# First head's attention operands made on the chip, and the q, k and value products moved into the first maxima steps

## The diff under test

The products of q, k and v leave `attention_operands`. For head 0 TensorE multiplies `h_T` by weights whose columns are repeated into the layout of the operand's rows (`w_rows`), ScalarE and VectorE make of each bank the whole value and the rounded upper part with a sign, and a sum of the two is written straight into head 0's operand: one quarter of q and all of k there, the other three quarters of q in `attention`. The q, k and v products of all heads (`FIRST`) are issued two at a time behind each of the first 7 maxima steps, into the banks of `ps_s` and `ps_o`. ScalarE takes them out twice, GpSimd makes the lower parts, SyncE stores them; heads 1 and 2 are loaded behind the negated rows of units 0 and 1. The expert weights and the output weights are loaded at the start of `attention_operands`, where ScalarE also makes the experts' upper parts. The fills of heads 1 and 2 and other work of GpSimd are spread over units 1 to 8, and the bias of z over units 16 to 31. The last gathers and stores of attention are issued in another order.

```diff
+    r = np.arange(P)
+    used = r % TILE_ROWS < ROWS
+    q_lo, k_lo = used & (r % ROWS >= PARTS * HD), used & (r % PARTS == 1)
+    one = (r == ROWS) | (r == ROWS + 1)
+    c["c_rows"] = np.stack([q_lo, 1 - 2 * q_lo, k_lo, 1 - 2 * k_lo, 0 * one, one], axis=1)
...
+    def fill(self, pool, link, b):
+        for op in (self.q[b], self.k[b]):
+            for at in (ROWS, MAX_AT + ROWS):
+                link(pool.memset(op[at:at + TILE_ROWS - ROWS, :].bitcast(F32), 0.0))
+        link(pool.memset(self.k[b][ROWS:ROWS + PARTS, :].bitcast(F32), 1.0))
+        pool.nop().then_inc(self.filled, 1)
...
+    def scalar_turned(self, act, name, b, src):
+        return act.activation(self.turned[b][:, :], src, ACT.Identity, bias=self.sign_bias[name][:, :],
+                              scale=self.sign[name])
+    def vector_turned(self, dve, name, b, src):
+        return dve.tensor_scalar(self.turned[b][:, :], src, self.bias_rows[name], self.sign[name], ALU.add, ALU.mult)
+    def scalar_lo_rows(self, act, name, b, src):
+        return act.activation(self.whole[b][:, :], src, ACT.Identity, bias=self.lo_bias[name][:, :],
+                              scale=self.is_lo[name])
+    def joined(self, eng, dst, b):
+        return eng.tensor_tensor(dst, self.whole[b][:, :], self.turned[b][:, :].bitcast(F32), ALU.add)
...
-    u.stage("h_T", "DDDD")
-    for n in range(CHUNK):
-        u.stage(f"q{n}", "L")
-        u.stage(f"k{n}", "L")
-    u.stage("v", "DDDD")
+    u.stage("h_T", "DADA")
+    u.stage("rows", "LLLLL")
+    items = [("q", 0), ("k", 0), ("k", 1), ("k", 2), ("k", 3)]
...
             for dst, src in loads:
                 sp.dma_start(dst, src).then_inc(loaded, 16)
-            for m, (n, name) in enumerate(names):
-                sp.wait_ge(lo_ready, m + 1)
-                sp.dma_start(scr[name].rearrange("h e a t -> (h e) a t")[:, :, cols(n)], part[name][:, :, cols(n)].bitcast(F32))\
-                  .then_inc(stored, 16)
-            sp.wait_ge(stored, 16 * len(names))
+            sp.wait_ge(rows_loaded, 16)
+            for name in "qk":
+                b = a["b" + name]
+                src = bass.AP(b.tensor, b.offset, [[1, HD], [0, PARTS], [1, 1]])
+                for at in (0, ROWS // 2, MAX_AT, MAX_AT + ROWS // 2):
+                    sp.dma_start(pw.bias_rows[name][at:at + ROWS // 2, :], src, allow_slow_non_contiguous=True)\
+                      .then_inc(bias_loaded, 16)
+            for e in range(2):
+                ew.load(sp, a, e, e, w_loaded[e])
+            for dst, src in ho.loads(a):
+                sp.dma_start(dst, src).then_inc(ho.loaded, 16)
...
+            for name in "qk":
+                link(pool.tensor_tensor(pw.lo_bias[name][:, :], pw.bias_rows[name], pw.is_lo[name], ALU.mult))
+                link(pool.tensor_tensor(pw.sign_bias[name][:, :], pw.bias_rows[name], pw.sign[name], ALU.mult))
+                for at in (0, MAX_AT):
+                    dst = pw.w_rows[name][:, at:at + ROWS].rearrange("p (o e c) -> p o e c", o=PARTS, e=HD)
+                    src = pw.w[name][:, 0:HD].rearrange("p (e c) -> p e c", c=1).to_broadcast([P, HD, PARTS])
+                    for o in range(PARTS):
+                        link(pool.tensor_copy(dst[:, o], src))
+            pool.nop().then_inc(w_ready, 1)
...
             norm_y.scalar_sqrt(act)
+            for e in range(2):
+                act.wait_ge(w_loaded[e], 32)
+                ew.scalar_hi(act, e)
             norm_12.scalar_sqrt(act)
...
+            act.wait_ge(w_ready, 1)
+            for m, (name, n) in enumerate(items):
+                if m >= 3:
+                    act.wait_ge(rows_ready, m - 2)
+                if m % 2 == 0:
+                    act.wait_ge(pe_unit, u.number("rows", m) + 1)
+                    pw.scalar_turned(act, name, m % 3, bank("rows", m)).then_inc(turned_ready, 1)
+                else:
+                    act.wait_ge(turned_ready, m + 1)
+                pw.scalar_lo_rows(act, name, m % 3, bank("rows", m)).then_inc(lo_ready, 1)
...
+            turn(1)
+            join(0)
+            join(1)
+            turn(3)
+            for m in (2, 3, 4):
+                join(m)
...
+            pe.wait_ge(w_ready, 1)
+            for m, (name, n) in enumerate(items):
+                pe.wait_ge(dve_taken, n // 2 + 1)
+                if n:
+                    pe.wait_ge(act_taken, (n + 1) // 2)
+                pe.matmul(bank("rows", m), pw.w_rows[name][:, :], h_T[:, cols(n)], start=True, stop=True)\
+                  .then_inc(pe_unit, 1)
...
+        FIRST = [("rows", 1), ("q", 0), ("v", 0), ("k", 0), ("q", 1), ("k", 1), ("v", 1), ("rows", 2), ("q", 2),
+                 ("k", 2), ("v", 2), ("q", 3), ("k", 3), ("v", 3), ("rows", 3)]
+        PARTED = [(kind, c) for kind, c in FIRST if kind != "v"]
+        STORED = [(kind, c) for kind, c in FIRST if kind in "qk"]
+        BEFORE_ROW = 6
+        def first_bank(i):
+            return ps_o[:, :] if i % 4 == 3 else ps_s[:, i % 4, :]
...
-            for h in range(G):
-                for part in range(3):
-                    load(h, part)
-            for e in range(2):
-                ew.load(sp, a, e, e, w_loaded[e])
-            for dst, src in ho_loads:
-                sp.dma_start(dst, src).then_inc(ho_loaded, 16)
+            for m in range(BEFORE_ROW):
+                store_part(m)
             for u in range(N_UNIT):
                 neg_rows(u)
+                if u == 0:
+                    for m in range(BEFORE_ROW, len(STORED)):
+                        store_part(m)
+                    for b in range(CHUNK):
+                        sp.wait_ge(part_stored[b], 16 * (len(STORED) // CHUNK))
+                if u < G - 1:
+                    for n in range(3):
+                        load(u + 1, n)
                 if u >= 3:
                     gather(u - 3)
                 if u >= 6:
                     store(u - 6)
-                h, part = (u - CHUNK - 1) // CHUNK, (u - CHUNK - 1) % CHUNK
-                if h >= 0 and part < 3 and h + G < NH:
-                    if part == 0:
+                h, n = (u - CHUNK - 1) // CHUNK, (u - CHUNK - 1) % CHUNK
+                if h >= 0 and n < 3 and h + G < NH:
+                    if n == 0:
                         sp.wait_ge(score_ready, (h + 1) * NT * CHUNK)
-                    load(h + G, part)
-            for u in range(N_UNIT - 3, N_UNIT):
-                gather(u)
-                store(u - 3)
-            for u in range(N_UNIT - 3, N_UNIT):
-                store(u)
+                    load(h + G, n)
+            store(N_UNIT - 6)
+            store(N_UNIT - 5)
+            gather(N_UNIT - 3)
+            store(N_UNIT - 4)
+            store(N_UNIT - 3)
+            gather(N_UNIT - 2)
+            store(N_UNIT - 2)
+            gather(N_UNIT - 1)
+            store(N_UNIT - 1)
...
+            def lower_part(m):
+                kind, c = PARTED[m]
+                pool.wait_ge(first_act, m + 1)
+                if kind == "rows":
+                    ins = pw.joined(pool, q_op[0][:, first_cols(c)], m % 3)
+                else:
+                    s = part[STORED.index(PARTED[m]) % CHUNK]
+                    ins = pool.tensor_tensor(s[:, 1, :], pw.whole[m % 3][:, :], s[:, 0, :].bitcast(F32), ALU.subtract)
+                ins.then_inc(first_pool, 1)
+                pool.wait_ge(first_pool, m + 1)
...
+            def beside(u):
+                if u == 0:
+                    for m in range(BEFORE_ROW + 1, len(PARTED)):
+                        lower_part(m)
+                    pool.wait_ge(first_dve, CHUNK)
+                    for h in range(G):
+                        pool.tensor_copy(v_op[h][:, :, 0:HD], vs[:, h, :, :]).then_inc(v_ready, 1)
+                if u in (1, 2):
+                    pool.wait_ge(neg_ready, u + 1)
+                    so.fill(pool, link, u)
+                    pool.wait_ge(so.filled, u)
+                if u in (3, 4):
+                    for i in range(8 * (u - 3), 8 * (u - 2)):
+                        link(pool.tensor_scalar(x1[:, i, :], z[:, i, :], norm_y.shift[:, i:i + 1], None, ALU.add))
+                if u in (5, 6):
+                    for i in range(8 * (u - 5), 8 * (u - 4)):
+                        link(pool.tensor_scalar(z[:, i, :], z[:, i, :], norm_12.scale[:, 0, i:i + 1],
+                                                norm_12.shift[:, 0, i:i + 1], ALU.mult, ALU.add))
+                if u in (7, 8):
+                    ew.pool_lo(pool, u - 7)
+                if NT <= u < 2 * NT:
+                    if u == NT:
+                        pool.wait_ge(ho.loaded, 32)
+                    link(pool.tensor_tensor(z[:, u - NT, :], z[:, u - NT, :], ho.bo[:, :], ALU.add))
+            for m in range(BEFORE_ROW + 1):
+                lower_part(m)
             for u in range(N_UNIT):
                 split_neg(u)
-                if u == 0:
-                    for i in range(NT):
```

(171 more changed lines are left out.)

17 lines of the change are left out of this document (10 added, 7 removed).

## The computation

```python
def _self_attention(x, wq, bq, wk, bk, wv, bv, wo, bo):     # x: (1, 2048, 128), HEAD_DIM = 8, N_HEADS = 16
    b, s, d = x.shape
    q = ((x @ wq + bq) * HEAD_DIM ** (-0.5)).reshape(b, s, N_HEADS, HEAD_DIM)
    k = (x @ wk + bk).reshape(b, s, N_HEADS, HEAD_DIM)
    v = (x @ wv + bv).reshape(b, s, N_HEADS, HEAD_DIM)
    scores = jnp.einsum('bqhd,bkhd->bhqk', q, k)
    p = jax.nn.softmax(scores, axis=-1)
    o = jnp.einsum('bhqk,bkhd->bqhd', p, v).reshape(b, s, d)
    return o @ wo + bo
...
# in the ffn layer
h = _layer_norm(x, ln1_g, ln1_b)
h = _self_attention(h, wq, bq, wk, bk, wv, bv, wo, bo)
x = x + h
...
# around the layers
x = x + _layernorm(_L0_attn_ref(_layernorm(x), ...))      # Hyena
x = x + _layernorm(_L0_ffn_ref(_layernorm(x), ...))       # attention and experts
```

## Where the time went without the edit

| | |
|---|---|
| time, median of 3 runs | 1217.68 us (1217.45 to 1220.39) |
| profiled execution | 1218.69 us, span 1216.9 us |
| busy | PE 1060.8 (87%), DVE 984.4 (81%), ACT 832.8 (68%), POOL 212.2 (17%) |
| row maxima, L1189 on DVE | 512 of 1211 ns |
| exponentials, L1163 on ACT | 1024 of 604 ns |
| attention's operands, `attention_operands` | first instruction at 198.34 us |
| first maxima product of attention | 256.33 us |
| first score product | 289.35 us |

### Its profile

The page is one execution under the profiler, slowest core; times in us unless marked ns, Lnnn a source line. Parts: engine busy times, 40 slices in busy tenths (PEclk is TensorE's granted clock), DMA queues, the critical chain, the costliest instruction groups (busy, mean ns, idle before and its releaser), DMA issues. The chain is left out here.

```text
span 1216.9 us, 17999 instructions
## 1 busy us (share of the span) xinstructions
PE 1060.8 (87%) x6124; PEld 577.4 (47%) x6124; DVE 984.4 (81%) x1354; ACT 832.8 (68%) x1538; POOL 212.2 (17%) x465
## 2 busy tenths in 40 slices
PE   4879993454999999999999999999999758999994
PEld 2679792321333333333333333333333246877773
DVE  5876668554999999999999999999999366777777
ACT  4642521204888888888888888888888636888874
POOL 1300004514211111111111111111111226111100
PEclk9899997755999999999999999999999968999998
DMA  6131110421011111111111111111100110321001
GB/s 145 72 77 67 36 37 9 153 87 41 11 30 40 41 51 29 40 47 35 40 40 49 34 40 43 44 32 41 50 14 14 25 39 8 127 99 52 34 35 35
DMA packets 65839, 59.11 MB, mean 49 GB/s; under 512 B 48651, under 2 KB 58931, under 8 KB 62003
## 3 DMA queue, kind: packets, MB, share of 16 engines
q1 hardware_dynamic: 62496, 56.87, 15.9%
q10 hardware_dynamic: 3228, 1.18, 0.6%
q0 software_dynamic: 32, 0.00, 0.0%
HBM read 38.69 MB, written 5.31 MB: 36 GB/s over the span
## 5 line engine op out<-in xcount | busy, mean ns | idle before, releaser
L1189 DVE TENSOR_REDUCE at_maxes<-ps_m 128x1 f32<-128x1024 f32 x512 | 604.4, 1211 | 71.1 <-PE ps_m L1251 66.1
L1163 ACT ACTIVATE at_prob<-ps_s 128x512 f32<-128x512 f32 x1024 | 528.6, 604 | 106.3 <-PE ps_s L1239 106.3
L1251 PE MATMUL ps_m<-so_k,so_q 64*128 64x512 f32 x1024 | 417.5, 475 | 26.1 <-DMA so_q<-scr_q 24.7
L1239 PE MATMUL ps_s<-so_q,so_k 64*128 64x512 f32 x1024 | 375.9, 447 | 34.0 <-DMA so_q<-at_neg_T 15.4
L1239 PEld LDWEIGHTS ps_s<-so_q,so_k 64*128 64x128 f32 x1024 | 170.9, 186 | 334.4 <-ACT at_prob L1163 305.3
L1267 PE MATMUL ps_o<-at_prob,so_v 128*32 128x512 f32 x2048 | 273.7, 607 | 0.0
L1251 PEld LDWEIGHTS ps_m<-so_k,so_q 64*128 64x128 f32 x1024 | 172.9, 189 | 72.7 <-DVE at_maxes L1189 38.5
L1106 POOL TENSOR_TENSOR so_neg_parts<-at_neg,at_zeros 128x4 fp32r<-128x4 f32 x64 | 13.0, 203 | 580.9 <-DVE at_neg L1195 580.9
L1600 ACT ACTIVATE ex_hid<-ps_h,ex_b_e 128x512 f32<-128x512 f32 x128 | 90.7, 709 | 32.6 <-PE ps_h L1778 30.1
L1601 ACT ACTIVATE ex_hid_hi<-ps_h,ex_b_e 128x512 fp32r<-128x512 f32 x128 | 91.3, 713 | 0.0
L1562 DVE TENSOR_TENSOR ex_hid_lo<-ex_hid,ex_hid_hi 128x512 fp32r<-128x512 f32 x112 | 84.2, 794 | 0.0
(11 more groups left out here) (256 smaller groups left out, 1174.5 us busy)
## 6 DMA issues: line engine op xcount, KB each, us to landing
so_k<-scr_k SPq DMA_DIRECT2D x32, 256.0 KB
so_q<-scr_q SPq DMA_DIRECT2D x64, 128.0 KB
at_groups<-at_o_out SPq DMA_DIRECT2D x256, 32.0 KB, 2.0
ex_gate_b<-scr_gate SPq DMA_DIRECT2D x8, 1024.0 KB, 4.7
ew_w<-in_L_ffn_w_dram SPq DMA_DIRECT2D x16, 256.0 KB, 4.0
so_q<-at_neg_T SPq DMA_DIRECT2D x256, 1.0 KB
hy_m_fwd<-in_c_fwd_dram SPq DMA_DIRECT2D x1, 2112.0 KB, 8.4
hy_m_inv_i<-in_c_inv_dram SPq DMA_DIRECT2D x1, 2112.0 KB, 8.1
```

Of the source, the lines that this page charges most:

```text
L1163: act.activation(prob[n % 3][:, BANK * j:BANK * (j + 1)], score_bank(n * CHUNK + j), ACT.Exp)\
L1189: dve.tensor_reduce(maxes[:, t % NT, half:half + 1], ps_m[:, half, :], AX.X, ALU.max).then_inc(max_done, 1)
L1239: pe.matmul(score_bank(at), k_op[b][0:TILE_ROWS, P * k:P * (k + 1)], q_op[b][0:TILE_ROWS, BANK * c:BANK * (c + 1)], start=True, stop=True)\
L1251: ins = pe.matmul(ps_m[:, c // 2, BANK * (c % 2):BANK * (c % 2 + 1)], q_op[h % G][rows, P * i:P * (i + 1)], k_op[h % G][rows, BANK * c:BAN ...
```

## Expected

Two empty stretches, not an engine, bound the kernel: waits of 24.66 us before the first maximum and 15.37 us before the first score. Earlier scores 29, clock +2, stall -3, net 28 us, gave 1190 us, range 1179 to 1203.

## Timing with the edit

Change in run time: -1.2%.

The kernel after takes 1203.70 us (1202.78 to 1204.83, 4 runs) beside 1217.57 us for the kernel before on the same chip: a ratio of 0.9882, 95% interval 0.9864 to 0.9900, or 13.9 us less. The profiled execution took 1202.78 us, with a span of 1201.0 us.

The account below looks back on a forecast made before the run.

Parts of the forecast that it names:

- Head 0 needs no trip through DRAM: Before the first maximum: head 0's operands skip the round trip, moving the first maximum from 256.33 to about 233 us.
- 4 us more: At the operand stage: the square root waits for expert weights and four ScalarE copies, estimated at 4 us.
- The first score waits for a row behind the weight loads: Before the first score: TensorE waits 15.37 us for the negated maxima row, issued behind the weight loads on one queue.
- Seven maxima steps with products: 27 us: Maxima steps, 17.6 us before: two slow steps of about 5 us, five of 3.2, last product and evictions, 27 us.
- First score near 260 us: Start of the scores: near 260 us instead of 289.35, 29 us earlier.
- A stall of 3 us for head 1's load ahead of the second row: Before the second negative row: head 1's loads go ahead, some 6 to 8 us against a 10.4 us unit, stall 3.
- A warmer clock gives 2 us: At the first scores: a warmer clock gains some 2 us.
- the 3 us: Term of the sum: stall for head 1's loads ahead of the second negative row, a loss of 3 us.
- the -2: Term of the sum: gain of some 2 us from a warmer clock at the first scores.
- the 29 us of the earlier start: Term of the sum: scores start near 260 us instead of 289.35, a gain of 29 us.
- the sum of 28: Whole kernel: 29 us earlier scores, plus 2 for the clock, minus 3 for the stall, net 28 us gained.

## Review

### Why the forecast was right in direction and twice too large

The main cause of the measured 13.9 us is this. The change takes 26.5 us out of the operand stage, as head 0 no longer goes out to DRAM and back. It gives 14.2 us back from the first score on, most of it, 9.27 us, in a new wait of TensorE. The scores are made in units of four steps, each needs a row of negated maxima that a small DMA puts into the q operand, and the row of the second unit (unit 1) is held up by the load of head 1's operands, issued just ahead of it. That load is slow for its shape: each of its two k loads reads the same 16 rows twice, with the two copies as the outermost dimension, and with head 1's load alone on its way the DMA share was 0.13 at 51 GB/s for ten microseconds, which is two of the 16 engines. With each k load split into two of 16 rows the kernel after took 1198.2 us and that wait was 2.34 us.

The same split in the kernel before, with nothing else changed, took 1199.9 us, 18.5 us less, ratio 0.9851, where the whole change has 0.9882. Only 4.8 us of that came in the operand stage; 13.2 came from the wait for the first unit's row, which had stood behind the same kind of load. So the two edits gain in different places, and yet they hardly add: with the k loads split in both kernels, the whole change is worth 1.7 us (1198.2 against 1199.9), and the 95% intervals of the two ratios overlap.

That the row is held by how the loads ahead of it run, and not by its place in a queue or by bytes behind it, is shown from three sides. With head 1's loads on ScalarE's queue the row still landed 11.7 us after its last issue (12.4 before). With head 2's loads taken from behind it the wait was still 8.68 us. With the k loads split it landed after 4.9 us. That the row runs on the very engines of the k loads is argued, not shown. The Trainium skill, page "DMA: Bandwidth & Descriptors", section "Why a DMA increments its semaphore by 16 and not by 1", states that a DMA is given the largest number of engines up to 16 that divides the slowest dimension of both its sides, and for these queues the lowest-numbered ones. By that rule a k load and a row copy, each with an outermost 2 on one of its sides, share the same two engines; the traces agree with the count for the k loads (a share of 0.12 to 0.13), and no run here shows the engines' numbers.

Point by point:

- **Head 0 needs no trip through DRAM.** Right, and more than forecast. The first maxima product was put at 233 us and came at 228.04. The square root, which now waits for ScalarE's copies of the expert weights, was delayed about as said: 17.1 us behind the start of the stage instead of 13.9, where I took 4 us more. ScalarE's eight passes took 0.77 to 0.78 us each and not 0.69, 6.3 us in all. But VectorE's eight normalizations took 2.14 us where the kernel before needs 5.37, and the stage began 1.8 us earlier. Neither was in the sum, so the 5 us are luck.
- **The first score waits for a row behind the weight loads.** Only in part. With the weight loads moved out of the way in the kernel before, the wait of 15.37 us fell to 10.14; with its k loads split and the weights left in place, to 2.18 us.
- **Seven maxima steps with products: 27 us.** They took 31.3. Two slow steps of 5 us and five of 3.2 were forecast. There was one of 5.4, then four of 3.0 to 3.1, then one of 8.1. The two clock levels were right (up to 2.07 us for a product in the first step, 1.02 later), but GpSimd's order was not looked at: the split of unit 0's negated maxima stands behind seven lower parts (differences that GpSimd makes of the products), VectorE waited 3.56 us for it, TensorE 3.15 us for VectorE, and the granted clock fell from 1.00 to 0.56 in the two microseconds behind it. With the split ahead of the last two of these the stretch was 26.3 us.
- **First score near 260 us.** It came at 259.37, by two errors that cancel: 5 us too late a start and 4.3 us too short a stretch.
- **A stall of 3 us for head 1's load ahead of the second row.** This is the step that failed. The mechanism was right and the size was not: 9.27 us, and 0.72 at the next unit. I divided the bytes by 129 GB/s, 6 to 8 us for one head. That figure was misread: its window, from 232 to 256 us, also holds the stores of the operands (383 GB/s from 234 to 236 us), and the loads of the three heads were not through at its end. From 238 to 256 us, with loads alone, the rate was 82 GB/s, and the last ten microseconds of one head's load ran at 51 GB/s. The 14.6 us that head 0's operands needed after their last issue, from 241.7 to 256.33 us, stood in the timeline. Counted from the last issue of head 1's load at 266.0 us they give 280.6, and the row came at 281.15.
- **A warmer clock gives 2 us.** It gave none. The scores did start at the high clock (0.50 us for a score product instead of 0.79), but without the two waits, first score to last eviction took 679.7 us and not 677.9. The slow stretch was not saved: in the kernel before the clock was 0.50 from the first score at 289 to 300 us, in the kernel after from 264 to 270 and again, behind the wait, from 281 to 284 us. The length of the wait doesn't set the 1.8 us: 1.2 us of them are there when the first tile of attention's output is taken out, and as much with the k loads split, where the wait is 2.34 us. What they are was not tested.
- **The end of attention.** It was left out of the sum and cost 2.4 us: the last gather was issued 3.25 us after its tile was ready, behind a store that waited for a normalization, where it had been 0.02 us. With the order of the last gathers and stores as before, the kernel took 1201.1 us and that stretch 10.0 us instead of 12.4.

With 9.99 for the 3 us, +1.8 for the -2, +2.4 for the end, and 30.0 for the 29 us of the earlier start, the sum of 28 becomes 15.8 us, and the spans of the two profiled executions differ by 15.9. So of the 12 us that the sum was too large, 7.0 are the stall, 3.8 the clock and 2.4 the end, less 1.0 for the earlier start. The 1.8 us by which the operand stage began earlier are in the 15.8 too, and the change has no part in them; the medians differ by 13.9.

### What to carry to other kernels

Price a load by the time from its last issue to the first reader of that one load, not by the average rate of a window that holds other transfers, and read the DMA share while it runs: 0.13 of 16 engines with work outstanding is two of them, and here a small, urgent copy issued behind such a load waited for it on the same queue (12.4 us) and on another (11.7 us). Try the shape of the load (its outermost dimension) before moving work around it. When work moves forward, look at each in-order queue for what now stands ahead of the small step that everyone waits for; here it was so three times, in SyncE's rows, in GpSimd's split and in the last gather.

### What was unexpected of the hardware

- The gain of the split was a factor of 2.4 in rate, though the DMA share rose by 5. In the kernel after the rate was 52 GB/s at a share of 0.13 in the tail of a load, that is 52 / (0.13 x 16) = 25 GB/s for each busy engine; with the k loads split it was 123 GB/s at 0.67, or 11.5 GB/s for each. The second figure is rough: these windows hold q loads and the row too, and slices of 1 us in them show shares up to 1.19.
- VectorE's plain scalar operations wait for a fill that GpSimd runs. Its eight passes over 128x128 (`op_zn`) took 2.14 us with GpSimd idle and 5.37 us in the kernel before, where GpSimd was filling operands with zeros at the same time. The small 128x16 addition at the start of the stage took 1.79 us beside a fill of 1.83 us in the kernel before, with or without the split loads, and 0.52 us beside a fill of 0.53 us in the kernel after: it ended with the fill each time. The batch statistics took 0.87 us for four in both kernels, with fills beside them or not.
- TensorE's granted clock fell while it was busy: in the kernel after score products went from 0.50 to 0.79 us at 264.45, after more than 2 us in which the engine was busy all the time. Before these it had stood still for 3.15 us until 249.59, 1.54 us until 259.37 and 0.93 us until 261.28. What the fall followed from was not tested.
